# Unread products in nine waits of TensorE, in a kernel of attention, experts and attention

**Profile.** One profiled execution on the slowest core, in us unless ns is written; L12 is line 12 of the kernel. 1 busy time (PEld: TensorE's weight loads), 2 busy tenths in 40 slices (PEclk: granted clock), 3 DMA queues, 4 the chain that ended last, 5 costly groups with the idle time before them and its releaser, 6 DMA issues.

```text
span 1825.5 us, 30995 instructions
## 1 busy us (share of the span) xinstructions
PE 1634.1 (90%) x9842; PEld 1262.4 (69%) x9843; DVE 830.5 (45%) x1934; ACT 802.2 (44%) x1585; POOL 506.7 (28%) x829
## 2 busy tenths in 40 slices
PE   6789989999749999999999936699989999999998
PEld 4456656666438888888888823477767777777766
DVE  5568778788730000000000026466646655556543
ACT  3456656676512222222222214455545555555431
POOL 1144545555430000000000035433333344342000
PEclk7899999999969999999999978899999999999999
DMA  6555545555432122121222134333323223332100
GB/s 161 164 145 144 132 119 143 128 145 143 171 119 84 34 89 88 35 83 34 89 83 86 34 96 118 89 88 84 79 80 79 79 80 87 85 87 70 36 10 13
DMA packets 131319, 169.59 MB, mean 93 GB/s; under 512 B 15248, under 2 KB 107440, under 8 KB 130432
## 3 DMA queue, kind: packets, MB, share of 16 engines
q1 hardware_dynamic: 108912, 118.07, 24.6%
q0 software_dynamic: 12496, 40.64, 6.6%
q10 hardware_dynamic: 9792, 9.44, 1.5%
HBM read 108.31 MB, written 55.59 MB: 90 GB/s over the span
## 4 chain that ended last, share of the span: by engine, by line
PE 73%; issue 7%; DVE 6%; ACT 4%; DMA 3%; POOL 1%; SPq 1%; ACTq 0%; DVEq 0%; POOLq 0%
PE ps L1077 14%; PE ps L1102 11%; PE ps L1086 7%; PE ps L1068 7%; PE ps L1184 6%; PE ps L768 6%; PE ps L890 5%; PE ps L866 4%; PE ps L876 4%; PE ps L905 2%; PE ps L925 2%; PE ps L1166 2%; ACT pr L1267 1%; ACT Qst L1272 1%; DMA Qst<-qk_parts 1%
## 5 line engine op out<-in xcount | busy, mean ns | idle before, releaser
L1565 DVE TENSOR_REDUCE mx<-ps 128x2 f32<-128x512 f32 x512 | 349.5, 690 | 177.5 <-PE ps L866 154.2
L1267 ACT ACTIVATE pr<-ps 128x512 f32<-128x512 f32 x512 | 299.7, 598 | 138.8 <-PE ps L876 122.3
L1102 PE MATMUL ps<-xnT,ew 128*128 128x256 f32 x1024 | 248.1, 387 | 24.7 <-issue 14.7
L1077 PE MATMUL ps<-hid,ew 128*128 128x256 f32 x1152 | 255.3, 380 | 1.3 <-ACT hid L1347 1.0
L1752 DVE TENSOR_TENSOR ey<-ps,eb 128x512 f32<-128x512 f32 x36 | 24.9, 692 | 499.2 <-PE ps L1086 499.2
L866 PE MATMUL ps<-Kst,Qst 96*128 96x256 bf16 x1024 | 202.2, 281 | 49.6 <-DMA Qst<-qk_parts 27.7
L1077 PEld LDWEIGHTS ps<-hid,ew 128*128 128x128 f32 x1152 | 216.0, 190 | 30.9 <-ACT hid L1347 3.0
L1102 PEld LDWEIGHTS ps<-xnT,ew 128*128 128x128 f32 x1024 | 186.1, 191 | 63.4 <-issue 25.5
L876 PE MATMUL ps<-Qst,Kst 120*128 120x256 bf16 x1024 | 198.0, 275 | 16.8 <-ACT pr L1267 15.2
L866 PEld LDWEIGHTS ps<-Kst,Qst 96*128 96x128 bf16 x1024 | 87.9, 100 | 137.7 <-DVE mx L1565 43.8
L1347 ACT ACTIVATE hid<-ps,c 128x256 f32<-128x256 f32 x144 | 59.7, 472 | 207.8 <-PE ps L1068 207.8
(11 more groups left out here) (235 smaller groups left out, 2198.1 us busy)
## 6 DMA issues: line engine op xcount, KB each, us to landing
qk_parts<-parts SPq DMA_DIRECT2D x64, 384.0 KB, 2.7
Kst<-qk_parts SPq DMA_DIRECT2D x64, 192.0 KB
Qst<-qk_parts SPq DMA_DIRECT2D x64, 192.0 KB
ex<-expert_in SPq DMA_DIRECT2D x37, 256.0 KB, 2.7
expert_out<-ey ACTq DMA_DIRECT2D x36, 256.0 KB, 2.1
Kst<-qk_parts SPq DMA_DIRECT2D x64, 128.0 KB
Qst<-qk_parts SPq DMA_DIRECT2D x64, 128.0 KB
ew<-in_W POOLq DMA_DIRECT2D x16, 512.0 KB, 5.7
```

What stands on the lines that cost most here:

```text
L1077: last = mm(bank(2 + m, 0), w2[:, k, m * P:m * P + P], hid[:, 0, k, :], start=k == 0, stop=k == MB - 1)
L1102: last = mm(bank(b, u), Wgu[:, k, lo:lo + P], n2T[:, k, :], start=k == 0, stop=k == KB - 1)
L1267: go(pr[:, h % 8, :, :].rearrange("p a s -> p (a s)"), bank(T_BANK + h % 2), ACT.Exp, scale=SCALE).then_inc(a.exp_done, 1)
L1565: v.reduce_max(mx[:, :, h], two(S_BANK + h % 2), axis=AX).then_inc(a.s_max, 1)
```

**Timings so far.**

| what | value |
|---|---|
| time before, median of 3 executions | 1831.83 us (1826.62 to 1832.28) |
| the profiled execution's own time | 1827.03 us |
| its span in the profile | 1825.5 us |
| TensorE: matmuls / weight loads | 1634.1 us (90%) / 1262.4 us (69%) |
| VectorE / ScalarE / GpSimd | 830.5 us (45%) / 802.2 us (44%) / 506.7 us (28%) |
| mean granted TensorE clock | 0.961 |
| chain that ended last, by engine | PE 73%; issue 7%; DVE 6%; ACT 4%; DMA 3% |

**Reference program.**

```python
def reference(x, cond_256, ...):
    # phase A: attention over 16 heads, reweighted by a coherence gate and a field softmax
    x = x + _L0_cond_ref(x, cond_256, ...)
    x = x + _L1_cond_ref(x, cond_256, ...)      # a fixed rotation of the features
    # experts: the two best of 8 experts for each row, three products each
    x = x + _L2_cond_ref(x, cond_256[:, None, :], ...)
    # phase C: RMS norm, attention over 16 heads, RMS norm, gated MLP
    x = x + _L3_cond_ref(x, cond_256, ...)
    return x

def _L2_cond_ref(x, genre_embed, ...):
    ...
    topk_w, topk_i = jax.lax.top_k(gate_w, TOP_K)
    cw = jnp.sum(jax.nn.one_hot(topk_i, E, dtype=x.dtype) * topk_w[..., None], axis=-2)
    h1 = jax.nn.relu(jnp.einsum('bsh,ehm->bsem', x, W1) + b1)
    h2 = jax.nn.relu(jnp.einsum('bsem,emn->bsen', h1, W2) + b2)
    out_e = jnp.einsum('bsen,enh->bseh', h2, W3) + b3
    return jnp.einsum('bseh,bse->bsh', out_e, cw)

def _attention(x, Wq, Wk, Wv, Wo):
    ...
    attn = jnp.einsum('blhd,bmhd->bhlm', q, k) / scale
    p = jax.nn.softmax(attn, axis=-1)
    o = jnp.einsum('bhlm,bmhd->blhd', p, v).reshape(B, L, D)
    return o @ Wo.T
```

**Change tried.** A helper `keep_busy(n, b)` is added to TensorE's program. It issues `n` float32 products of a 128x128 block of `W0` with 256 columns of `W0`, and writes them to bank `b` of PSUM, where nobody reads them. It is called ahead of nine waits, in two steps of the prelude's `setup`, and with three more waits that keep the bank free for it (`A.s_max`, `C.pv_read`). Nothing else is changed.

```diff
--- before.py
+++ after.py
@@ -762,6 +762,11 @@
         def _(pe):
             mm = nc.tensor.matmul
 
+            def keep_busy(n, b):
+
+                for _ in range(n):
+                    mm(bank(b, 0), W0[:, 0, 0:P], W0[:, 0, 0:S], start=True, stop=True)
+
             def project(a, src, wat, w, b):
                 for m in range(KB):
                     for k in range(KB):
@@ -790,6 +795,7 @@
             last = mm(ps[:, 0, 192:192 + B * XP], ones[0:CD, :], ggz[:, :, :].rearrange("p b e -> p (b e)"),
                       start=True, stop=True)
             last.then_inc(pre_pe, 1)
+            keep_busy(6, 4)
             pe.wait_ge(pre_in, 16)
             pe.wait_ge(pre_act, 1)
             for k in range(KB):
@@ -801,9 +807,12 @@
                     last = nc.tensor.transpose(ps[:, 3, m * E + k * P:m * E + k * P + P], rot[:, k, m * P:m * P + P],
                                                c("ident"))
             last.then_inc(pre_pe, 1)
+            keep_busy(12, 4)
 
             def setup(h):
 
+                if h in (1, 3):
+                    keep_busy(1, 5)
                 if h == 2:
                     pe.wait_ge(pre_act, 2)
                     for k in range(KB):
@@ -979,6 +988,9 @@
                     if h == 5 and i.has(-3):
                         if i.has(-1):
                             pe.wait_ge(A.m_cut, i.n * 2)
+                        if i.is_(B + 2):
+                            pe.wait_ge(A.s_max, B * H)
+                            keep_busy(14, S_BANK)
                         pe.wait_ge(pick_done, i.n - 2)
                         ranks(i.at(-3))
                     if h == 6 and i.has(-2):
@@ -1039,6 +1051,7 @@
             steps(pe, phase_a, 0, 2, 3)
 
 
+            keep_busy(24, S_BANK)
             pe.wait_ge(counted, 1)
             pe.wait_ge(rank_read, B)
 
@@ -1091,6 +1104,7 @@
             total = pe.value_load(firsts[0:1, XP:XP + 1], min_val=0, max_val=TILES)
             pe.wait_ge(ey_read, total)
             pe.wait_ge(w3_in, 48)
+            keep_busy(32, S_BANK)
 
             def w3at(name, k, lo, hi):
                 return Wq3[:, k, at3[name][0] + lo:at3[name][0] + hi]
@@ -1146,6 +1160,7 @@
                         front(i.at(1), front_slots(i).index(h))
                     if h == 15 and i.is_(-1):
                         pe.wait_ge(C.high_cut, 2)
+                        keep_busy(15, S_BANK)
                         for part in range(3):
                             front(i.at(2), part)
                     if h in (5, 9, 14) and i.has(-1):
@@ -1196,6 +1211,9 @@
                             pe.wait_ge(C.m_cut, i.n * 2 + 1)
                         else:
                             pe.wait_ge(act_done, (i.n - 2) * HB)
+                        if i.is_(2):
+                            pe.wait_ge(C.pv_read, 2)
+                            keep_busy(12, PV_BANK + 1)
                         pe.wait_ge(xr4_done, i.n - 1)
                         turn_rows(x4r, LO_BANK, tr4_made)
                     if h == 13 and i.has(-2):
@@ -1212,6 +1230,11 @@
                         pe.wait_ge(act_done, (i.n - 2) * HB + 1)
                         gate_up(i.at(-2), 2, HI_BANK)
 
+                if i.is_(1):
+                    keep_busy(10, PV_BANK)
+                if i.is_(2):
+                    pe.wait_ge(C.pv_read, 1)
+                    keep_busy(14, PV_BANK)
                 for h in range(H):
                     if i.has(0):
                         scores(C, i, h)
```

**Outcome.** Change in run time: -0.42%.

The kernel after took 1823.35 us in the median (1817.94 to 1829.78, 8 executions), the kernel before 1831.16 us (1826.62 to 1835.94, 8 executions of the same comparison). The ratio is 0.9958 with a 95% interval of 0.9940 to 0.9976: faster by 0.42%, or 7.8 us.

The account below looks back on a forecast made before the run. TensorE's half-clock work behind nine unchanged waits was taken to lie on the path. Of some 15 us if every clock held, 6 to 7 us were expected after partial fills; forecast 1825 us, range 1816 to 1832 us.

Parts of the forecast that it names:

- The waits stay, and the clock behind them changes.: Nine waits of TensorE: a transfer or other engines' chain ends them, unchanged; only the half clock behind them can change.
- A product costs 0.22 us, so the products fill only 40 per cent of the waits.: Fill at full clock, 3.62 us / 16 per product: 32 fill 7 us of 16.3 us, 24 fill 5 us of 12.2 us.
- Its shares: Part of the gain kept per wait: 16.3 us wait nothing; 4 to 5 us idle a third; 3 to 4 us about half.
- If every clock held, 15 us would come.: Phase A's start, first expert tile and phase C: half of each slow stretch behind a wait, together some 15 us.
- the 4 us at the beginning of phase A: Start of phase A, running at 0.50 clock: about 4 us counted if the clock held through every wait.
- the 3 us at the experts: First expert tile, 16 products taking 6.14 us against 3.62 us later: 3 us counted if the clock held.
- the 2 us each for the first two sequences of phase C: First two sequences of phase C: 2 us each, half the slow stretch; eight products of a projection take 3.56 us.
- the three later waits, put at 1.3 to 1.5 us each: Three later waits of phase C: 1.3 to 1.5 us counted behind each if the clock held.
- The products end before their waits do, so they cost nothing.: Unread products in the waits: no cost, as even at half clock (0.44 us each) they end before their waits.
- the forecast's way to the slower side: Added bank waits or late products reach past a release, pushing stages back some 2 us at several places, to about 1838 us.

**Why the time was met, and which steps of the prediction were wrong.**

The main cause: the unread products keep TensorE's clock at full speed through waits at the beginning of phase C, so that the work released there runs at full clock. With the five calls of phase C alone the kernel took 1827.81 us against 1833.29 us (ratio 0.9972, interval 0.9958 to 0.9985); with those of phase A's beginning alone the ratio was 0.9999, with those ahead of the experts alone 1.0000. The product of the three is 0.9971; the whole change measured 0.9958 (0.9940 to 0.9976), so phase C accounts for about 5 of 7.8 us. Where the other 2 to 3 us come from is not shown; they lie within the intervals. That it is the length of the fill, not the presence of the calls and of their added waits, showed when every count was halved: the clock was at half again behind the long waits, or fell soon after the shorter ones, and the ratio was 0.9995 (0.9982 to 1.0007).

- **The waits stay, and the clock behind them changes.** Right. The wait behind the last expert ended as late as before (19.86 against 19.92 us from the last layer), and behind six of the nine waits work that came out at half clock before came out at full clock after (1.99 against 3.56 us for the second sequence's first projection); at the first expert tile and the first sequence of phase C only the turn of rows did, and the rows behind the wait for the ranks (0.18 against 0.19 us) tell nothing. Half-clock time fell from 142 to 66 us, worked out from the mean clock.
- **A product costs 0.22 us, so the products fill only 40 per cent of the waits.** Wrong by a factor of two, and this was the step of the price: 16 rows of a group had been taken for 16 products, but the profile shows two rows for each float32 product (eight products of the first layer are x16, 32 calls are x64). A call costs 0.44 us at full clock and the counts fill some 85 per cent of the long waits. The Trainium skill ("FP8 and Floating Point Precision", TensorE Precision Notes) counts four passes through the array for a true float32 product; as an estimate 4 x 256 columns at 2.4 GHz are 0.43 us, and the trace agrees with 0.44 us. The prediction's picture of short fills was in effect tried: with halved counts no gain could be measured (ratio 0.9995), where the prediction had 6 to 7 us from such fills. Its shares were also added loosely: by its own price the wait of 12.2 us ahead of the first expert tile was left idle for 7 us, not 4 to 5, and the shares as stated make about 5 us.
- **If every clock held, 15 us would come.** Too high by about two, and this is what cancelled the wrong price. Of the 4 us at the beginning of phase A none showed: with those products alone the ratio was 0.9999 (0.9986 to 1.0011), and TensorE reached a load of `Qst` 2.1 us earlier than in the kernel before and left it 0.3 us earlier. Of the 3 us at the experts none showed either (1.0000, 0.9988 to 1.0012); the clock fell within the first tile all the same (5.40 us where full clock gives 3.62 us). Of the 2 us each for the first two sequences of phase C, the first didn't come in the trace after (eight rows of the projection took 3.63 us), and part of the rest was lost in the store and load of the parts: in a kernel with the products of these two waits alone, whose trace shows both projections at full clock, a lead of 4.1 us over the kernel before had become 1.6 us when the load landed (4.3 to 4.4 us and 2.9 us over two other kernels without products in phase C), and the ratio was 0.9989 (0.9976 to 1.0001). Only the three later waits, put at 1.3 to 1.5 us each, gave what was counted: with their products alone the kernel took 1827.78 us against 1831.85 us, ratio 0.9979 (0.9963 to 0.9994), about 3.8 us.
- **The products end before their waits do, so they cost nothing.** The outcome came, but the reason given, that they fit even at half clock, was wrong with the price: by the true one, as an estimate from 0.44 us at full clock, a call costs 0.88 us at half clock, and 32 would take 28 us of a 16.3 us wait. They fit because they ran at full clock or nearly so. In four waits of the trace after there is no idle time between the last product and the work released, and yet the waits are not longer: the one for the ranks ahead of the experts is 7.1 us from the last work to the release before and after, although its 14 calls, in part at half clock, took 7.43 us there and 6.21 us in another kernel at full clock. These left nothing of the wait over. No added wait for a bank was seen to push a stage back, and the forecast's way to the slower side did not appear.

So the time, forecast at 1825 us and measured at 1823.35 us, was met in part by luck, by two errors of opposite sign: half the true fill, and twice the true worth of a held clock. The Trainium skill ("TensorE: Matmul & The Clock Gate", Terms) puts the penalty of a low clock at the low time times the share of pulses held back; as an estimate from that, 76 us less at half clock would be worth 38 us. Measured were 7.8 us, so here that figure is far too high: half-clock time counts waits too, such as the 16.3 us behind the last expert in the kernel before, in which TensorE had nothing to run.

**What to carry to other kernels.**

Price filler work by the time of its own operand type, from the rows of one call: a float32 product may be several rows of the profile. Count a half-clock stretch as a gain only as far as the work in it runs up to the end without another wait: a stretch that feeds a store and a load can give part of it back there, here 1.4 to 2.5 of some 4 us. Size the fill to the wait: with half of it no gain could be measured here (0.9995, 0.9982 to 1.0007). And do not read a lead of 1 or 2 us from one trace of each kernel: traces of kernels that had not yet run different instructions lay up to 3 us apart 46 us from the start.

**What the runs showed that was not expected.**

The clock can fall after the wait has ended, in the work that the fill was to protect. Behind the last expert the products ended 1.29 us ahead of the release; the turn ran at full clock (0.66 us), another 1.17 us passed, and then the eight rows of the projection took 3.63 us. With the calls of phase C alone it was the same (gaps of 1.26 and 1.17 us, then 3.63 us). With only the products of the two waits ahead of the first two sequences of phase C, a program that is the same up to there, the sequence with gaps of 1.27 and 1.17 us kept full clock (1.99 us). The same fill can thus hold or not; what decides it was not tried.

The store of the second sequence's parts at the beginning of phase C tended to take longer the earlier it started. Counted on the kernel before's clock from the last expert, it took 9.08 us from 1093.2 us on with only the products ahead of the first two sequences, and 7.92 and 8.19 us from 1094.8 us on in the kernel after and with the calls of phase C alone. In the four traces without products ahead of these two sequences it started between 1097.2 and 1097.6 us and took 6.19 us (the kernel before), 7.03, 7.14 and 7.32 us; with halved counts it took 6.11 us from 1099.5 us on. A start 4 us earlier thus ended 1.2 to 2.5 us earlier. What it shared the queues with was not tried.
